# One paired value product at the end of the attention loop, and a table term moved past it

**Profiler page.** One profiled execution on the slowest core, in us unless ns is written; L12 is line 12 of the kernel. 1 busy time (PEld: TensorE's weight loads), 2 busy tenths in 40 slices (PEclk: granted clock), 3 DMA queues, 4 the chain that ended last, 5 costly groups with the idle time before them and its releaser, 6 DMA issues.

```text
span 427.0 us, 6939 instructions
## 1 busy us (share of the span) xinstructions
PE 417.7 (98%) x2459; PEld 295.8 (69%) x2465; DVE 347.0 (81%) x705; ACT 248.9 (58%) x780; POOL 37.4 (9%) x58
## 2 busy tenths in 40 slices
PE   7999999999999999999999999999999999999897
PEld 3453455788885767778676686785597799937586
DVE  5789999987999899689899998978986788446831
ACT  2478898788547777748986578564505263220220
POOL 0010000040000001101001000110201015001000
PEclk9999999999999999999999999999999999999999
DMA  7599120500002015993555835698566988530000
GB/s 230 224 188 413 44 93 2 198 2 22 30 2 98 1 51 123 220 295 72 128 124 101 196 70 100 156 205 338 101 121 211 390 297 220 104 123 2 2 2 26
DMA packets 14592, 56.82 MB, mean 133 GB/s; under 512 B 1824, under 2 KB 2912, under 8 KB 13280
## 3 DMA queue, kind: packets, MB, share of 16 engines
q1 hardware_dynamic: 11104, 39.31, 24.9%
q0 software_dynamic: 3456, 17.11, 21.3%
HBM read 41.40 MB, written 0.26 MB: 98 GB/s over the span
## 4 chain that ended last, share of the span: by engine, by line
PE 83%; DVE 9%; ACT 2%; DMA 2%; issue 1%; POOL 1%; SPq 0%; DVEq 0%; ACTq 0%
PE PS L479 11%; PE PS L1840 10%; PE PS L450 9%; PE PS L451 9%; PE PS L452 9%; PE PS L1869 3%; PE PS L1179 3%; PE PS L1313 3%; PE PS L530 3%; PE PS L1855 2%; PE PS L1161 2%; DMA raw_dt.float<-in_wk_nat 2%; PE PS L489 1%; PE PS L1164 1%; PE PS L1165 1%
## 5 line engine op out<-in xcount | busy, mean ns | idle before, releaser
L613 ACT ACTIVATE sq_dt.float<-PS 128x128 bf16<-128x128 f32 x256 | 67.0, 279 | 26.9 <-PE PS L452 20.4
L479 PE MATMUL PS<-s_dt.float,ctx_ring_dt.float 128*128 128x512 f32 x128 | 57.8, 593 | 0.0
L613 ACT ACTIVATION_READ_ACCUMULATOR sq_dt.float<-PS 128x1 f32 x256 | 53.6, 209 | 0.0
L450 PE MATMUL PS<-wkc_dt.float32r,ctx_hi_dt.float32r 128*128 128x512 f32 x128 | 51.5, 403 | 0.1
L451 PE MATMUL PS<-wkT_dt.float32r,ctx_hi_dt.float32r 128*128 128x512 f32 x128 | 50.0, 390 | 0.0
L452 PE MATMUL PS<-wkc_dt.float32r,ctxT_ring_dt.float32r 128*128 128x512 f32 x128 | 50.0, 390 | 0.0
L1840 PE MATMUL PS<-wch_dt.float,xs_dt.float 128*128 128x512 f32 x96 | 42.0, 592 | 0.0
L479 PEld LDWEIGHTS PS<-s_dt.float,ctx_ring_dt.float 128*128 128x128 f32 x128 | 23.6, 190 | 23.6 <-issue 23.0
L695 ACT ACTIVATE luttmp_dt.float<-low_bit_dt.float,vec_dt.float,small_dt.float 128x1536 f32<-128x1536 uint8 x24 | 38.5, 1654 | 2.0 <-DMA lutw_dt.float<-luttmp_dt.float 2.0
L708 POOL DMA_DIRECT2D lutw_dt.float<-luttmp_dt.float x21 | 18.4, 875 | 207.4 <-DVE luttmp_dt.float L702 207.4
L702 DVE SCALAR_TENSOR_TENSOR luttmp_dt.float<-idx_dt.float,luttmp_dt.float 128x1536 f32<-128x1536 uint8 x21 | 36.5, 1755 | 0.0
(11 more groups left out here) (312 smaller groups left out, 859.1 us busy)
## 6 DMA issues: line engine op xcount, KB each, us to landing
lutw_dt.float<-luttmp_dt.float POOLq DMA_DIRECT2D x21, 768.0 KB, 6.2
wch_dt.float<-in_chunks SPq DMA_DIRECT2D x5, 1024.0 KB, 7.9
ctxT_ring_dt.float<-in_ctxT SPq DMA_DIRECT2D x8, 512.0 KB, 3.3
ctx_ring_dt.float<-in_ctx SPq DMA_DIRECT2D x8, 512.0 KB, 3.4
keysT_dt.float<-in_ctxT SPq DMA_DIRECT2D x8, 512.0 KB, 7.2
keys_dt.float<-in_ctx SPq DMA_DIRECT2D x8, 512.0 KB, 8.0
zu_dt.float<-in_wproj SPq DMA_DIRECT2D x1, 2048.0 KB, 7.2
A_first_dt.float<-in_wproj SPq DMA_DIRECT2D x1, 2048.0 KB, 8.0
```

The costliest lines, as they stand in the source:

```text
L450: nc.tensor.matmul(o, x_hi, hi[:, c, :], start=c == 0, stop=False)
L479: last = nc.tensor.matmul(mix_bank(b, c), keysr[k][:, t, c * 128:c * 128 + 128], sS[k][:, t, :], start=t == 0, stop=t == KT - 1)
L613: last = nc.scalar.activation(sq[:, (4 * hf + g) * D:(4 * hf + g + 1) * D], key_bank(b, 2 * t + hf)[:, g * D:(g + 1) * D], ACT.Square, acc ...
```

**Timings so far.**

- median of 3 runs: 428.82 us (428.65 to 429.05)
- the profiled execution: 429.2 us, span 427.0 us
- granted TensorE clock, mean: 1.0
- PE busy: 417.7 us (98%)
- VectorE busy: 347.0 us (81%)
- ScalarE busy: 248.9 us (58%)
- chain that ended last: PE 83%, VectorE 9%, ScalarE 2%, DMA 2%
- table terms on VectorE (line 702, with a leaf as input): 21 x 1755 ns
- table leaves on ScalarE (line 695): 24 x 1654 ns
- table additions by DMA (line 708): 21 x 768 KB, median 6.2 us from issue to landing

**Reference program.**

```python
x = x + _L0_xattn_ref(_layernorm(x), ctx_2048, ...)     # here: the cross-attention of the change
x = x + _L0_attn_ref(_layernorm(x), ...)                # a state-space layer
x = x + _L0_ffn_ref(_layernorm(x), Wr, Wg, Wu, Wd)      # 8 experts, 2 per token
x = x + _L1_xattn_ref(_layernorm(x), ctx_2048, mask)
x = x + _L1_attn_ref(_layernorm(x), Wq, Wk, Wv, Wo)
x = x + _L1_ffn_ref(_layernorm(x), lut, gate_idx, up_idx, down_idx)   # w = lut[idx], a table of 16

# inside the first one, per batch b of 8, s = 32 tokens, 512 context rows, 16 heads, 8 groups, d = 128
kvx = einsum('bsi,oi->bso', cond, w_kv_x)               # cond is ctx_2048
kx, vx = split(kvx, 2)
xout = _gqa(qx, _ln(kx), vx)
cat = concatenate([core, xout], -1)
catq = fp8_roundtrip(bf16(clip(cat / proj_smooth, -448, 448)))
return einsum('bsi,oi->bso', catq, wproj) * (proj_in_scale * proj_w_scale)
```

**Change tried.** Batches 6 and 7 are taken as a fourth pair through the same `values`, `read_values` and `quantize_values` as the pairs before, in PSUM banks 4 and 5. The product of `px` for batch 7 waits for each half of the context product by itself. Of the sixth step's three table terms, the second moves behind those products and the third into the expert layer (item 2); the last step's three terms come at items 3 to 5 instead of 2 to 4, their leaves at items 2 to 4 instead of 1 to 3, and the reduction of the mask at item 6 instead of 4. GpSimd issues the third addition behind the layer-norm work of the state-space and expert layers.

```diff
--- before.py
+++ after.py
@@ -360,6 +360,9 @@
 
             return bank(q % 2 if isinstance(b, int) and b < 3 else (0, 1, 4)[q % 3])
 
+        def value_bank(p, hf, *dims):
+            return bank((4, 5)[hf] if isinstance(p, int) and p == 3 else (7, 3)[hf], *dims)
+
         def mix_bank(b, c, *dims):
             return bank((3, 7)[c] if isinstance(b, int) and b == B - 1 else 5 + c, *dims)
 
@@ -523,11 +526,13 @@
                 if hf == 0:
                     pe.wait_ge(px_ready, 4 * p + 4)
                     pe.wait_ge(v_read, 2 * p + 1)
-                else:
+                    if isinstance(p, int) and p == 3:
+                        pe.wait_ge(shifted, 8)
+                elif not (isinstance(p, int) and p == 3):
                     pe.wait_ge(scaled, 28 if isinstance(p, int) and p == 2 else 8 * p + 16)
                 for g in range(4 * hf, 4 * hf + 4):
                     for c in range(CT):
-                        last = nc.tensor.matmul(bank(3 if hf else 7)[:, (g % 4) * 128:(g % 4 + 1) * 128],
+                        last = nc.tensor.matmul(value_bank(p, hf)[:, (g % 4) * 128:(g % 4 + 1) * 128],
                                                 wvT[:, c, g * D:(g + 1) * D], px[:, c, 2 * g:2 * g + 2, :],
                                                 start=c == 0, stop=c == CT - 1)
                 last.then_inc(v_full, 1)
@@ -562,15 +567,6 @@
             with pe.Fori(1, 3) as i:
                 step(2 * i, 0)
                 step(2 * i + 1, 1, pair=i - 1)
-            def values_of(k, nb, groups):
-
-                for g in groups:
-                    for c in range(CT):
-                        last = nc.tensor.matmul(bank(nb)[:, g * 64:(g + 1) * 64], wvT[:, c, g * D:(g + 1) * D],
-                                                px[:, c, 2 * g:2 * g + 2, k * S:(k + 1) * S],
-                                                start=c == 0, stop=c == CT - 1)
-                last.then_inc(v_full, 1)
-
             step(6, 0, late_pair=2)
             step(7, 1, more=False)
             pe.wait_ge(sq_ready, 8 * B)
@@ -579,15 +575,11 @@
             pe.wait_ge(sum_read, 7)
             total(7)
             mix(7, 1, 1)
-            pe.wait_ge(px_ready, 14)
-            pe.wait_ge(shifted, 8)
-            values_of(0, 4, range(G))
-            pe.wait_ge(px_ready, 16)
-            for hf in range(2):
-                values_of(1, 6 if hf else 5, range(4 * hf, 4 * hf + 4))
+            values(3, 0)
+            values(3, 1)
             project_out(0, range(8, NH), 4)
-            project_out(1, range(8), 8)
-            project_out(1, range(8, NH), 9)
+            project_out(1, range(8), 7)
+            project_out(1, range(8, NH), 8)
 
         def split_A(act, b):
 
@@ -702,8 +694,8 @@
             nc.vector.scalar_tensor_tensor(lutt[:, m, :] if k else lutw[:, m, :], idx[:, m, :], float(2 * k),
                                            lutt[:, m, :], ALU.is_equal, ALU.mult).then_inc(lut_term, 1)
 
-        def add_terms(pool, k):
-            for m in range(3):
+        def add_terms(pool, k, parts=range(3)):
+            for m in parts:
                 pool.wait_ge(lut_term, 3 * k + m + 1)
                 pool.dma_start(lutw[:, m, :], lutt[:, m, :], accum_op=ALU.add).then_inc(lut_added[m], 16)
 
@@ -880,7 +872,7 @@
                 dve.wait_ge(v_full, 2 * p + hf + 1)
                 if p or hf:
                     dve.wait_ge(catx_ready, 2 * p + hf)
-                src = bank(3 if hf else 7, 8, 64)
+                src = value_bank(p, hf, 8, 64)
                 y = y_q.rearrange("p (a q) -> p a q", a=8)
                 nc.vector.tensor_tensor(y, src, inv_smooth[:, NH + 8 * hf:NH + 8 * hf + 8].unsqueeze(2)
                                         .broadcast_to([128, 8, 64]), ALU.mult).then_inc(v_read, 1)
@@ -917,39 +909,21 @@
             normalise(6, 0)
             dve.wait_ge(core_added, 1)
 
-            def quantize_heads(b, nb, heads):
-
-                dve.wait_ge(catx_ready, 6 if b == 6 else 7 + heads.start // 8)
-                n = heads.stop - heads.start
-                y, e, m = (v[:, 0:n * S] for v in (y_q, e_q, m_q))
-                self_step(nc.vector.tensor_tensor(y.rearrange("p (a q) -> p a q", a=n), bank(nb, NH, S)[:, heads, :],
-                                                  inv_smooth[:, NH + heads.start:NH + heads.stop].unsqueeze(2)
-                                                  .broadcast_to([128, n, S]), ALU.mult))
-                self_step(nc.vector.tensor_scalar(y, y, FP8_MAX, -FP8_MAX, ALU.min, ALU.max))
-                self_step(nc.vector.tensor_scalar(e.bitcast(u16), y.bitcast(u16), 0x7F80, None, ALU.bitwise_and))
-                self_step(nc.vector.tensor_scalar(m, e, FP8_MIN_NORMAL, ROUND, ALU.max, ALU.mult))
-                self_step(nc.vector.tensor_tensor(y, y, m, ALU.add))
-                nc.vector.tensor_tensor(catx[:, heads, b * S:(b + 1) * S], y.rearrange("p (a q) -> p a q", a=n),
-                                        m.rearrange("p (a q) -> p a q", a=n), ALU.subtract).then_inc(catx_ready, 1)
-
-            term(dve, LUT_STEPS, 1)
-            term(dve, LUT_STEPS, 2)
             dve.wait_ge(r_ready, 8)
             self_step(nc.vector.scalar_tensor_tensor(nm, bank(2), -1.0, R, ALU.mult, ALU.mult))
             self_step(nc.vector.scalar_tensor_tensor(R, nm, 2.0, R, ALU.add, ALU.mult))
-            dve.wait_ge(pctx, 16)
             for c in range(CT):
+                dve.wait_ge(pctx, 15 + c)
                 nc.vector.tensor_tensor(px[:, c, :, S:2 * S], mix_bank(7, c, NH, S), R.rearrange("p (a q) -> p a q", a=NH),
                                         ALU.mult).then_inc(px_ready, 1)
-            dve.wait_ge(v_full, 7)
-            quantize_heads(6, 4, slice(0, NH))
+            term(dve, LUT_STEPS, 1)
             for hf in range(2):
-                dve.wait_ge(v_full, 8 + hf)
-                quantize_heads(7, 6 if hf else 5, slice(8 * hf, 8 * hf + 8))
+                read_values(3, hf)
+                quantize_values(3, hf)
             dve.wait_ge(proj_out, 1)
             nc.vector.scalar_tensor_tensor(x[:, 0, :], bank(0)[:, 0:C], pscale, x[:, 0, :], ALU.mult, ALU.add)\
                 .then_inc(first_ready, 1)
-            dve.wait_ge(catx_ready, 9)
+            dve.wait_ge(catx_ready, 8)
             nc.vector.memset(nt[:, 29:30], 0.0).then_inc(loop_over, 1)
 
 
@@ -1394,8 +1368,8 @@
                 silu(n)
                 if n + 2 < NE - 2:
                     hi_of_experts(n + 2)
-                if 1 <= n <= 3:
-                    leaf(act, LUTN // 2 - 1, n - 1)
+                if 2 <= n <= 4:
+                    leaf(act, LUTN // 2 - 1, n - 2)
                 if n == 1:
                     act.wait_ge(gap_ready, 1)
                     nc.scalar.activation(gate2[:, 0, :], gate2[:, 1, :], ACT.Tanh, scale=0.5).then_inc(gap_tanh, 1)
@@ -1457,10 +1431,11 @@
                 nc.gpsimd.tensor_tensor(rs[:, halves], var[:, halves], minus_half[:, halves], ALU.pow).then_inc(ln_rstd, 1)
 
             step(nc.gpsimd.memset(minus_half, -0.5))
-            add_terms(pool, LUT_STEPS)
+            add_terms(pool, LUT_STEPS, range(2))
             for j in range(TT):
                 deviations_of(6 + j, slice(j, j + 1))
             deviations_of(8, slice(0, TT))
+            add_terms(pool, LUT_STEPS, range(2, 3))
             pool.wait_ge(ld_w["mask"], 16 * B)
             pool.wait_ge(proj_out, 2)
             pool.wait_ge(gu_full, 7)
@@ -1628,9 +1603,11 @@
                 if n + 2 < NE - 2:
                     lo_of_experts(n + 2)
                 add_expert(n - 1)
-                if n < 5:
-                    term(dve, LUT_STEPS + 1, n - 2)
-                if n == 4:
+                if n == 2:
+                    term(dve, LUT_STEPS, 2)
+                elif n < 6:
+                    term(dve, LUT_STEPS + 1, n - 3)
+                if n == 6:
                     dve.wait_ge(mask_ready, 1)
                     step(nc.vector.tensor_reduce(attends, mask, AX, ALU.max))
             activate(7)
```

**Effect.** The edit hardly moved the run time (-0.36%).

| | before | after |
|---|---|---|
| median | 428.75 us (427.87 to 429.33, 9 runs) | 427.40 us (425.52 to 428.10, 9 runs) |
| ratio of the runs | | 0.9964, 95% interval 0.9949 to 0.9979 |
| the profiled execution | 429.2 us, span 427.0 us | 427.4 us, span 425.6 us |
| PE busy | 417.7 us | 414.7 us |
| VectorE busy | 347.0 us | 347.2 us |

The account below looks back on a forecast made before the run. The loop's end was taken as a chain where TensorE and VectorE alternate, with all behind hanging on it: -1.9 to -2.0 us there, nothing counted for table work in the experts, giving 426.9 us, range 426.1 to 428.1.

Parts of the forecast that it names:

- faster: Whole kernel: faster than the kernel before by over 0.2%, chance 0.84; within 0.2% 0.09, slower 0.07.
- The loop's end: From the last batch's context product to the last projection: earlier refining, paired products, two rounding chains; -1.9 to -2.0 us.
- The last rounding: VectorE's rounding at the loop's end: two chains of 2.9 us, catx complete near 317.0 instead of 318.99 us.
- The wait between `px` and the pair's first half: TensorE's value products begin 0.3 us after the second product ends near 309.1; first half ready near 311.2 us.
- Table work in the experts: Other table work moved into the experts, where TensorE is the limit and VectorE has pauses; counted as nothing.
- strongest way to a slower kernel: In the experts, ScalarE awaits a table addition's landing before the sixth Silu; at 12.4 us landing, 3.3 us lost, 430.2 us.
- tolerance: Sixth expert's down product, at 362.6 after the gain, tolerates about 9 us of landing for an addition issued near 350.5.

**Why the prediction was right, and which term was mis-sized.**

The change took 428.75 us to 427.40, 426.9 was predicted with a range of 426.1 to 428.1, and "faster" was held likely.

- **The loop's end: right to 0.1 us.** The forecast was 1.9 to 2.0 us less, because VectorE, freed of two table terms, can refine the last batch's reciprocal earlier, and because the last two batches taken as a pair cost TensorE half the value products and VectorE two rounding chains instead of three. The last rounding was expected near 317.0 us. In the trace of the changed kernel it ends at 316.68, in an execution that came to this stretch 0.41 us early. The wait between `px` and the pair's first half is 2.1 us, as the forecast had it, but made up otherwise: 0.05 us until TensorE starts and 2.06 for the first 16 passes, where 0.3 for an operand load and about 1.8 had been put. From batch 6's `px` to the first normalised `h` the kernel before takes 17.41 us and the changed one 15.51: 1.90 less.
- **That pair and terms only pay together** was in the arithmetic, not said. Each part alone gains next to nothing: with the pair alone the stretch takes 17.33 us and the kernel 429.02 (ratio 1.0004, interval 0.9989 to 1.0019); with the table terms moved alone, 17.40 us and 429.36 (ratio 1.0018, interval 1.0004 to 1.0033). With the terms in the way `px` comes late and a pair has nothing to start on; with single batches an early `px` finds TensorE still in the 3.5 us of the first batch's value products, and three rounding chains follow as before.
- **Table work in the experts: counted as nothing, measured as 0.89 us.** This is the term that was mis-sized. The forecast named the mechanism as its strongest way to a slower kernel: the last leaf on ScalarE waits until a table addition has landed and stands ahead of the sixth Silu. It was judged harmless at the profile's median landing of 6.2 us with about 9 us of tolerance. The addition landed after 9.67 us. The expert layer's sixth down product then found TensorE idle for 0.61 us and came 0.63 us late. Another 0.26 go because it starts from idle: in the kernel before, its first pass begins 0.16 us ahead of the end of the group before it (364.43 against 364.59), and its eight passes take 1.89 us from the first start to the last end, against 1.99 in the changed one, both at a granted clock of 1.00. Together that is the 0.89 by which the stretch from `h` to the copy of `hT` grew (54.63 to 55.52 us). Making that leaf one item later, with its term and the mask's reduction changing places, brings the stretch back to 54.64 us and the kernel to 426.63.
- **Why 9.7 us and not 6.2.** The median was taken over 21 additions in all sorts of company. This one was issued 0.6 and 0.2 us behind two loads of 512 KB. The addition's first packet starts at 354.46, 4.17 us behind its issue; for the same transfer issued onto quiet engines at 300.37 it is 1.43 us. From its first packet to its landing it then took 5.50 us against 4.30. So 2.7 of the 3.9 us too many passed before its first packet, while 255 of the two loads' 288 packets ran. The other 1.2 came beside the last packets of the loads (until 355) and the next addition (issued at 356.20); how they share them is not shown. Requesting one of these loads later, and changing nothing else, brought the first packet to 2.26 us behind the issue and the landing to 6.8 us, and removed the loss (54.65 us, kernel at 426.92); issuing the addition 2.67 us later made it land in 7.57 us and cost 0.57 us more instead of 2.67. The Trainium skill says in "DMA: Bandwidth & Descriptors", section "Queues, rings and completion order", that each DMA engine takes turns between the queue rows for which it has work, one whole packet at a time. This trace does not bear out turns for the addition in those 4.17 us, with 255 packets of the loads and none of its own; but the profile does not tell when the addition's descriptors were ready, nor whether its packets are those of the page, so the rule is not refuted either, and why the addition started so late stays open.
- **What would have shown it ahead.** The tolerance, 9.1 us by the forecast's terms, was right (the landing took 9.67 and TensorE was idle for 0.61, so 9.06), but it was compared with a median of the whole kernel. The kernel before has three additions in this same stretch, and they landed after 7.1, 8.8 and 8.6 us, and the longest of its 21 took 9.1; against a tolerance of 9.1 that is hardly a margin.

The main cause of the measured time is thus: 1.90 us saved at the loop's end by taking the last two batches together once the terms are out of the way (with the product that waits for each half of the context product, whose own share is not measured), less 0.89 us for a Silu that waits behind the landing of a table addition. That makes 1.01 us; the runs gave 1.35 by the medians (ratio 0.9964, interval 0.9949 to 0.9979, that is 0.9 to 2.2 us) and, for the same kernel run again, 1.33 by the medians and a ratio of 0.9982 (0.9965 to 0.9998), which by itself would be a gain of under 0.2%. The sum of the forecast was 0.9 us too large by the trace; that the median still fell 0.5 us from the forecast and inside its range is in part the range's width and the noise of the runs. Where the single runs' spread of 2 to 3 us comes from stays open; the kernel before has it too, and the eight profiled executions differ ahead of the changed stretch (its start lies between 302.49 and 304.60 us).

**What to carry to other kernels.**

Where two engines alternate, work out each part of a change alone and then both: here either part alone gave 0.1 us or nothing at the loop's end and both gave 1.90. When a step that waits for a DMA is put in front of a step of the critical path, compare its tolerance with the landing times of the same transfer in that very stretch (here 7.1 to 8.8 us) and with the loads issued just ahead of it, not with the median (6.2). Such a wait can be mended by order: the waiting work one item later in the engine's program gave back 0.88 of the 0.89 us, without touching the transfer.

**What the runs showed of the hardware.**

The landing of one and the same transfer, 768 KB added from SBUF to SBUF, took from 5.7 to 9.7 us within one execution. The window view of the kernel after, over three of them from issue to landing (window, length, busy of PE, PEld, VectorE, ScalarE and GpSimd, clock, DMA busy share, GB/s):

```profile
300.37:306.10 5.73, 5.73 (x15) 2.50 (x14) 4.19 (x7) 2.10 (x6) 0.86 (x1) 1.00 0.69 137
310.67:316.50 5.83, 5.75 (x50) 5.55 (x48) 5.21 (x12) 0.00 (x0) 0.86 (x1) 1.00 0.68 135
350.29:359.96 9.67, 9.67 (x69) 9.18 (x68) 8.38 (x9) 2.70 (x3) 5.54 (x5) 1.00 0.96 230
```

Left alone it takes 5.7 to 5.8 us and leaves the DMA engines idle for 0.3 of the time; issued right behind two loads of 512 KB it takes 9.67 and they are busy for 0.96. Its first packet starts 1.43 us behind the issue in the two quiet cases and 4.17 us behind it in the other. From the issue to just ahead of that packet, 350.29 to 354.45, the view of the DMA queues has packets of the loads' queue alone (queue, kind, packets, MB, share of 16 engines):

```profile
q1 hardware_dynamic: 255, 0.97, 79.8%
```

That a value product of 128 columns costs what one of 64 did was expected, but is worth its number: the matmul groups of the kernel before and after, by line and form (count, busy us, mean ns):

```profile
L569 PE MATMUL PS<-px_dt.float,wvT_dt.float 128*128 128x64 f32 x64 | 7.3, 274 | 0.0
```

```profile
L535 PE MATMUL PS<-px_dt.float,wvT_dt.float 128*128 128x128 f32 x32 | 3.8, 278 | 0.8 <-DVE px_dt.float L917 0.8
```

Twice the columns in half the passes took about half the time: a pass of 64 columns and one of 128 both took 0.11 to 0.12 us (7.3 / 64 and 3.8 / 32), each with its own operand load of 128x128.
